# Two attentions re-tiled: one 32-partition lane per image, scores over 17 keys, keys and values placed per head ahead of time

**Profile.** One profiled execution on the slowest core, in us unless ns is written; L12 is line 12 of the kernel. 1 busy time (PEld: TensorE's weight loads), 2 busy tenths in 40 slices (PEclk: granted clock), 3 DMA queues, 4 the chain that ended last, 5 costly groups with the idle time before them and its releaser, 6 DMA issues. The chain is left out here.

```text
span 941.7 us, 16237 instructions
## 1 busy us (share of the span) xinstructions
PE 748.6 (80%) x5345; PEld 641.0 (68%) x5346; DVE 543.9 (58%) x992; ACT 507.5 (54%) x964; POOL 522.1 (55%) x407
## 2 busy tenths in 40 slices
PE   5999999999999026988888977869788754999930
PEld 4888888888887025888888865655566644899930
DVE  3899999999997034444544449961777530222223
ACT  1777777777777213555455538825485203555510
POOL 4577777777775157777777608940488252000044
PEclk9999999999999558999999999988979756999975
DMA  9745458745875666555555572000000251111112
GB/s 222 204 136 136 136 152 223 212 131 160 227 202 215 173 178 170 157 154 158 151 152 155 140 249 93 2 1 1 1 1 1 81 167 48 53 47 53 49 50 69
DMA packets 81497, 115.58 MB, mean 123 GB/s; under 512 B 11049, under 2 KB 61298, under 8 KB 81074
## 3 DMA queue, kind: packets, MB, share of 16 engines
q1 hardware_dynamic: 70066, 81.85, 30.7%
q0 software_dynamic: 11392, 33.24, 12.5%
HBM read 91.76 MB, written 23.30 MB: 122 GB/s over the span
## 5 line engine op out<-in xcount | busy, mean ns | idle before, releaser
L544 PE MATMUL psum<-power,tT 128*128 128x192 f32 x864 | 157.5, 337 | 67.7 <-DVE tT L647 67.2
L544 PEld LDWEIGHTS psum<-power,tT 128*128 128x128 f32 x864 | 143.4, 195 | 79.2 <-issue 41.1
L285 PE MATMUL ps<-dft,fold 112*112 112x97 f32 x1536 | 170.3, 265 | 19.5 <-POOL fold L252 11.2
L285 PEld LDWEIGHTS ps<-dft,fold 112*112 112x112 f32 x1536 | 164.5, 180 | 28.2 <-DVE folded L357 15.3
L490 POOL DMA_INDIRECT rows<-power_table,rank_row x144 | 144.3, 1002 | 70.1 <-issue 42.7
L259 POOL TENSOR_TENSOR ss<-uv 97x388 f32<-97x388 f32 x96 | 119.4, 1265 | 77.9 <-ACT uv L325 77.9
L593 ACT ACTIVATE scaled<-rows,swaps 128x384 f32<-128x384 f32 x144 | 80.5, 607 | 118.2 <-DMA rows<-power_table,rank_row 112.2
L647 DVE SCALAR_TENSOR_TENSOR tT<-rows,swaps,scaled 128x384 f32<-128x384 f32 x144 | 83.0, 618 | 100.9 <-ACT scaled L593 96.6
L252 POOL TENSOR_TENSOR fold<-img 112x896 f32<-112x896 f32 x48 | 101.9, 2123 | 13.3 <-DMA img<-in_x 7.7
L357 DVE TENSOR_TENSOR folded<-ps,far 112x388 f32<-112x388 f32 x192 | 98.5, 554 | 18.2 <-ACT far L313 18.2
L374 DVE TENSOR_TENSOR uv<-ps,odd 97x388 f32<-97x388 f32 x192 | 98.6, 554 | 14.3 <-ACT odd L318 12.8
(11 more groups left out here) (141 smaller groups left out, 1064.6 us busy)
## 6 DMA issues: line engine op xcount, KB each, us to landing
img<-in_x SPq DMA_DIRECT2D x48, 784.0 KB, 5.2
power_table<-power SPq DMA_DIRECT2D x16, 576.0 KB
power<-in_w_tok SPq DMA_DIRECT2D x3, 1728.0 KB, 10.4
power_table<-power SPq DMA_DIRECT2D x1, 4656.0 KB
power<-in_w SPq DMA_DIRECT2D x8, 579.0 KB, 8.4
power<-in_w SPq DMA_DIRECT2D x4, 1152.0 KB, 10.8
rows<-power_table,rank_row POOLq DMA_INDIRECT x144, 3.1
expert_inputs<-zeros SPq DMA_DIRECT2D x1, 2304.0 KB, 18.2
```

What stands on the lines that cost most here:

```text
L285: last = pe.matmul(ps1[0:HALF, j % 2, i, col:col + FREQ], fold[:, j // UPG % FOLD_RING, part, x0:x0 + HALF], dft[:, part * FREQ:(part + 1) ...
L544: last = pe.matmul(ps[:, q % 2, 0:DIM], points[:, j % SWAPPED, c, s].rearrange("p h b -> p (h b)"), wt[:, c, s, chunk, :], start=(chunk == ...
```

**Old kernel.**

- three runs: 945.91, 954.08, 954.78 us, median 954.08
- profiled execution: 943.5 us, span 941.7 us
- busy, share of the span: PE 80%, weight loads 68%, DVE 58%, ACT 54%, GpSimd 55%
- ring stage: table gathers on GpSimd (L490): 144 x 1.0 us, 70.1 us idle before them
- ring stage: DVE (L647): 83.0 us busy in 144 operations, 100.9 us idle before them, 96.6 of it waiting for ACT
- 580 to 600 us, inside the first attention's loop: PE 18.1, DVE 18.6, ACT 19.2, GpSimd 18.9 of 20 us busy, granted PE clock 1.00
- 700 to 720 us, inside the second one's: PE 17.2, DVE 17.2, ACT 16.2, GpSimd 17.4 of 20 us busy, granted PE clock 0.91
- expert weights: 8 loads of 579 KB (median 8.4 us to landing) and 4 of 1152 KB (10.8 us)
- end of the second attention, first expert row on PE: 743.2 us, 788.1 us

**Task.**

```python
# first attention (12 heads of 16; s = 17 tokens of one image)
scores = jnp.einsum('bqhd,bkhd->bhqk', q, k) / scale
scores = jnp.where(causal, scores, -jnp.inf)
attn = jax.nn.softmax(scores, axis=-1)
out = jnp.einsum('bhqk,bkhd->bqhd', attn, v).reshape(b, s, H * HS)
return out @ W_proj + b_proj
...
h = _layernorm(h + attention)
...
# second attention, then the experts
h = _layernorm(x, ln1_g, ln1_b)
qkv = h @ qkv_w.T
attn = jax.nn.softmax(jnp.einsum('bhnd,bhmd->bhnm', q, k) * scale, axis=-1)
a = jnp.einsum('bhnm,bhmd->bhnd', attn, v)
a = a.transpose(0, 2, 1, 3).reshape(b, n, d)
x = x + a @ proj_w.T + proj_b
h2 = _layernorm(x, ln2_g, ln2_b)
```

**Modification.** Eight units of 8 images replace the 11 groups. An image has a lane of 32 partitions (17 of them its queries), four lanes make 128 partitions, and two such sets lie side by side, so that a unit is 128 partitions x 24 (set, head) x 17 keys = 408 elements. Keys are multiplied by a head mask once for all tokens (`k_own`); values are projected by image, spread over 6 x 17 rows by a matmul (`own_values`) and multiplied by a head mask (`place_v`), all before the first scores. The subtraction moves from GpSimd to DVE; the division by the sum now follows the value product; the result is transposed back. Only the first attention adds a mask. In the ring stage ACT copies the queries and DVE places the keys. The first expert weights share memory with the placed keys and are loaded after the last scores of the second attention.

```diff
 HEADS, HEAD = 12, 16
-SLOT = 32
 KH = DIM // 2
+HPH = HEADS // 2
+UI = 8
+UT = UI * SEQ
+AUNITS = BATCH // UI
+LANES = 4
+LANE = P // LANES
+HS = HPH * SEQ
 SCALE = HEAD ** -0.5
 EXPERTS, HIDDEN, TOPK = 8, 768, 2
 HT = HIDDEN // P
...
-    tok = np.arange(TG)
-    own = tok[:, None] // SEQ == tok[None, :] // SEQ
-    causal = own & (tok[:, None] >= tok[None, :])
-    masks = np.stack([np.where(m, 0.0, -1e30) for m in (causal, own)], 1).astype(np.float32)
+    lane, key = np.arange(P) % LANE, np.arange(SEQ)
+    causal = np.where((lane[:, None] >= key[None, :]) | (lane[:, None] >= SEQ), 0.0, -1e30).astype(np.float32)
+    spread = (lane[:, None] == np.arange(HS)[None, :] % SEQ).astype(np.float32)
+    own_v = (np.arange(HS)[:, None] // SEQ == np.arange(DIM)[None, :] // HEAD % HPH).astype(np.float32)
     n = np.arange(P)
     e = np.arange(EXPERTS)
...
-        def batch_qk(b, j):
+            act.activation(batchT[0:KH, j % 2, :, 0:n], part, ACT.Copy).then_inc(batch_set, 1)
+
+        def batch_q(b, j):
             cls_batch = isinstance(b, int) and b == 0
             first, count = (0, 1) if cls_batch else (2 * b - 1, 2)
             n = count * BATCH
             act.wait_ge(batch_mm, b + 1)
-            for t in range(4):
-                last = act.activation(by_position(qk, first, count)[:, t], ps[0:KH, 3, t * P:t * P + n].rearrange(
-                    "p (s b) -> p s b", b=BATCH), ACT.Identity, bias=W["bqk"][:, t:t + 1])
-            last.then_inc(qk_out, 1)
+            part = ps[0:KH, 3, 0:2 * P].rearrange("p (h n) -> p h n", h=2)[:, :, 0:n]
+            act.activation(by_position(q_all, first, count), part.rearrange("p h (s b) -> p h s b", b=BATCH), ACT.Copy
+                           ).then_inc(q_out, 1)
...
+        def batch_k(b, j):
+            cls_batch = isinstance(b, int) and b == 0
+            first, count = (0, 1) if cls_batch else (2 * b - 1, 2)
+            n = count * BATCH
+            dve.wait_ge(batch_mm, b + 1)
+            for h in range(2):
+                part = ps[0:KH, 4, h * P:h * P + n].rearrange("p (s b) -> p s b", b=BATCH)
+                last = dve.tensor_tensor(by_position(k_own[:, h], first, count),
+                                         part[:, None, :, :].to_broadcast([KH, HPH, count, BATCH]),
+                                         W["own"][:, :, None, None].to_broadcast([KH, HPH, count, BATCH]), ALU.mult)
+            last.then_inc(k_out, 1)
+
...
 
-    sizes = [4 * HEADS * TG, 2 * HEADS * TG, 4 * HPH * TG]
-    at = [sum(sizes[:n]) for n in range(4)]
+    sizes = [AUNITS // 2 * UI * DIM, 2 * 2 * DIM, 4 * 2 * HEADS * SEQ, 2 * LANES * P, 2 * 2 * DIM]
+    at = [sum(sizes[:n]) for n in range(6)]
+    v_half = lambda buf: buf.rearrange("p (u g r e) -> p u r g e", u=AUNITS // 2, g=2, r=LANES)
     return {
...
-        "k_own": space[0:KH, at[2]:at[3]].rearrange("p (r a h t) -> p r a h t", r=2, a=2, h=HPH),
-        "v": sb("v", [TG, TGROUPS, HEADS, SLOT]),
-        "mx": sb("mx", [TG, 4, HEADS]),
-        "rs": sb("rs", [TG, 4, HEADS]),
+        "v_own": [v_half(space[0:HS, at[0]:at[1]]), v_half(sb("v_own", [HS, sizes[0]])[:])],
+        "v": space[:, at[1]:at[2]].rearrange("p (r n) -> p r n", r=2),
+        "s": space[:, at[2]:at[3]].rearrange("p (r h t) -> p r h t", r=4, t=SEQ),
+        "pT": space[0:HS, at[3]:at[4]].rearrange("p (r n) -> p r n", r=2),
+        "o": space[:, at[4]:at[5]].rearrange("p (r h d) -> p r h d", r=2, d=HEAD),
+        "mx": sb("mx", [P, AUNITS, 2 * HEADS]),
...
+
+    X_BANK, QK_BANK, V_BANK, OWN_BANK = 0, 1, 3, 4
+    SCORE_BANK, TURN_BANK, VALUE_BANK, BACK_BANK = 0, 2, 4, 6
 
...
+    def by_units(parts, tile_part=None):
 
 
         tiles = 0
...
...
                 if lag <= t < G + lag:
                     f(t - lag)
             if tile_part and t >= G + 2:
-                while tiles < TT and (t == G + 5 or (output_groups(tiles) <= t - 6 and tiles < 3 * (t - G - 1))):
+                while tiles < TT and (t == G + 3 or output_units(tiles) <= t - 4):
                     tile_part(tiles)
                     tiles += 1
 
-    def output_groups(t):
-
-        return min(G, -(-(t + 1) * P // TG))
+    def output_units(t):
+
+        return min(G, -(-(t + 1) * P // UT))
+
+    def image(u, g, r):
+        return (u * 2 + g) * LANES + r
 
...
+        else:
+
+            sp.wait_ge(sc_mm, G)
+            for e in range(EXPERTS):
+                sp.dma_start(W["w1_buf"][:, e], W["w1"][:, e]).then_inc(W["w1_in"], 16)
...
-        def subtract_max(g):
-            pool.wait_ge(maxed, g + 1)
-            pool.tensor_tensor(s[:, g % 4], s[:, g % 4], mx[:, g % 4, :, None].to_broadcast([TG, HEADS, TG]),
-                               ALU.subtract).then_inc(less, 1)
-
-        def share_out(g):
-            pool.wait_ge(summed, 2 * (g + 1))
-            pool.tensor_tensor(s[:, g % 4], s[:, g % 4], rs[:, g % 4, :, None].to_broadcast([TG, HEADS, TG]),
-                               ALU.mult).then_inc(shared_out, 1)
-
-        by_groups([(4, share_out), (2, subtract_max)])
...
         def projections(c):
             pe.wait_ge(xT_done, 2 * (c + 1))
             for t in range(4):
-                n = c * 4 + t
-                at_least(pe, qk_done, n - QK_BANKS + 1)
+                at_least(pe, qk_act, (3 * c, 3 * c, 3 * c + 1, 3 * c + 2)[t])
+                if t == 1:
+                    at_least(pe, k_dve, c)
                 for h in range(2):
-                    last = pe.matmul(psum[0:KH, 2 + n % QK_BANKS, 0:TC], W["wqk"][:, h, t * KH:(t + 1) * KH],
+                    last = pe.matmul(psum[0:KH, QK_BANK + t % 2, 0:TC], W["wqk"][:, h, t * KH:(t + 1) * KH],
                                      xT[0:KH, h, c * TC:(c + 1) * TC], start=(h == 0), stop=(h == 1))
                 last.then_inc(qk_mm, 1)
 
-        def project_v(g):
-            at_least(pe, v_done, g - 1)
-            for h in range(2):
-                last = pe.matmul(psum[0:TG, 6 + g % 2, 0:DIM], xT[0:KH, h, g * TG:(g + 1) * TG],
-                                 W["wv"][:, h, :], start=(h == 0), stop=(h == 1))
+        def project_v(u):
+            if L1:
+                pe.wait_ge(xT_done, 2 * min(NC, -(-((u + 1) * UT + LANE) // TC)))
+            at_least(pe, v_out, u)
+            for g in range(2):
+                for h in range(2):
+                    rows = KH if L1 else KH + h
+                    for r in range(LANES):
+                        first = image(u, g, r) * SEQ
+                        last = pe.matmul(psum[r * LANE:(r + 1) * LANE, V_BANK, g * DIM:(g + 1) * DIM],
+                                         xT[0:rows, h, first:first + LANE], W["wv"][0:rows, h, :],
+                                         start=(h == 0), stop=(h == 1))
             last.then_inc(v_mm, 1)
+
+        def own_values(u):
+            pe.wait_ge(v_out, u + 1)
+            at_least(pe, v_done, u)
+            for g in range(2):
...
+                for r in range(LANES):
+                    lane = slice(r * LANE, r * LANE + SEQ)
+                    last = pe.matmul(psum[0:HS, OWN_BANK + r, g * DIM:(g + 1) * DIM], W["spread"][lane, :],
+                                     v[lane, u % 2, g * DIM:(g + 1) * DIM], start=True, stop=True)
+            last.then_inc(own_mm, 1)
 
         if L1:
             x_transposes(0)
-            for c in range(NC):
-                if c + 1 < NC:
-                    x_transposes(c + 1)
-                projections(c)
+            projections(0)
+            x_transposes(1)
+            project_v(0)
+            project_v(1)
+            own_values(0)
+            projections(1)
+            own_values(1)
+            x_transposes(2)
+            project_v(2)
+            project_v(3)
+            own_values(2)
+            project_v(4)
+            own_values(3)
+            projections(2)
+            own_values(4)
+            first_v = 5
         else:
-
             pe.wait_ge(W["pad_set"], 1)
+            pe.wait_ge(W["ones_set"], 1)
+            qk_complete(pe)
+            first_v = 0
+        for u in range(first_v, G):
+            project_v(u)
+            if u > first_v:
+                own_values(u - 1)
+        own_values(G - 1)
         qk_complete(pe)
-        for g in range(G):
-            project_v(g)
-
-
-        def scores(g):
-            pe.wait_ge(k_ready, g + 1)
-            at_least(pe, masked, g)
-            for n in range(4):
-
-                last = pe.matmul(scores_psum[:, n, :], qk[:, n // 2, g * TG:(g + 1) * TG],
-                                 k_own[:, g % 2, n // 2, n % 2 * 3:n % 2 * 3 + 3, :].rearrange("p h t -> p (h t)"),
-                                 start=True, stop=True)
+
+
+        def scores(u):
+            at_least(pe, less, u - 1)
+            for g in range(2):
+                for h in range(2):
+                    for r in range(LANES):
+                        first = image(u, g, r) * SEQ
```

(276 more changed lines are left out.)

104 lines of the change are left out of this document (47 added, 57 removed).

**Outcome.** Slower: a run takes 2.0% more time than it did.

The changed kernel took 966.63 us (median of 10 runs, 963.61 to 972.2), the kernel before 945.94 us beside it: a ratio of 1.0201, 95% interval 1.0168 to 1.0234. It is slower, where 931 us was predicted. (The 931 us were 954.08, the median of the first three runs, less 23; as a ratio that is 0.976.) The profiled execution has a span of 963.0 us, 21.3 more than before.

A forecast was written before the change was run, and what follows sets the result against it. The prediction took the in-order queues of ACT, DVE and GpSimd, not PE, as the loops' limit. Loops -60, prologues +36 and ring work +1 gave -23 us: 931 us, range 914 to 947.

The forecast's parts named there:

- a placement unit: Value placement ahead of the scores: 3 us per unit, eight times, with DVE placing 1.8 us and PE spreading about 1.0.
- a round of a loop: In each attention's new softmax loop: about 5.6 us per round, eight rounds, with PE needing about 2.8 us.
- The lane and projection costs: PE costs read from the earlier profile: 24 value passes 0.94 us, 0.039 each; 0.33 us per 384 columns.
- 44 us per loop: Each attention's softmax loop, with fill, drain and output projection, takes 44 us: 30 saved, twice.
- the second prologue becomes 42 us: Second attention, ahead of its scores: 26.6 us becomes about 42, keys, projections and values partly overlapped: +15 us.
- the first prologue was 5 us: First attention, ahead of its scores: about 5 us before the change, growing to 26: +21 us.
- both old loops took 73.9: Old softmax loops, first scores to last residual addition: 73.9 us read for the second attention, assumed for the first.
- lanes overlap: Value passes on PE: lanes run at once, 0.039 us per pass, where 102 columns alone would cost 0.087.
- if they did not, the time would be 1,035 us: Strongest way to slower: 0.16 us per 192-column pass, prologues +110 us, loops saving only 28; slower by over 1%: chance 0.07.
- the key work moves to DVE: Ring stage: work on keys moves to DVE, which has slack there, costing +1 us.
- the later expert weights hide: After the second attention's scores: later expert weight loads hide behind the softmax tail and routing; no time added.

**Why the prediction was wrong.**

The forecast was 23 us less: each of the two softmax loops 30 us shorter, the prologues ahead of them (from the first value projection, or the end of the normalisations, to the first scores) longer by 21 and 15 us for the placement of the values, and 1 us more in the ring stage. The kernel took 2% more.

The main cause of the loss is TensorE's clock. In the first attention's value placement it stood at 0.50 of 2.4 GHz for 37 us, in the new loops at 0.53 to 0.68; the old loops had run at 0.95 and 0.91. With filler matmuls added, whose results nothing reads and which fill PE's waits, the clock was 1.00 in most of these stretches, and the same kernel took 943.9 us instead of 966.6, a ratio to the kernel before of 0.994 instead of 1.020. That is the whole loss. Filler cut into 32-column lanes did the same (945.1 us), and 12 filler matmuls ahead of the first value projection alone gave 957.1 us.

What goes ahead of the fall is a wait of PE. Before the value placement PE sat idle for 3.05 us until DVE had placed the last keys; the granted clock went from 0.96 to 0.50 there and did not return for the eight units of the placement, though PE had hardly a gap. With that wait moved behind the first projections, and nothing else changed, a unit took 2.93 us instead of 4.27 and the kernel 954.3 us. Two things limit this. Four of the ten executions of that kernel took 962.9 to 965.5 us all the same, at a lower mean clock than the other six, so the loss can come without the long wait; no trace shows how. And in two other kernels with the same wait (the one with ACT's order changed, and one with filler in the middle of the placement) the clock stayed at 1.00 through it and through the first unit's projections, and fell at the next pause, of 0.97 us. In the loops PE waits 1.3 to 2.4 us a round for scores, mask, maximum, exponent and ACT's copy. With the copy of an older unit put ahead of the exponent in ACT's queue, the kernel took 943.8 us: by my estimate some 10 us from the shorter chain, and some 12 us from the clock, which was at 1.00 in much of these loops. Why the clock rose there is not shown. The edits were not combined, so whether the forecast gain can be had is open.

The Trainium skill, page "TensorE: Matmul & The Clock Gate", Part 1, says that the array runs at 1.2 or 2.4 GHz and that activity releases the lower state. The two levels agree with the rows here (scores of one unit 1.59 and 0.91 us). The second part does not, if PE's busy time in the profile is that activity: from 556 to 589 us PE was busy for 30.96 of 33 us and the clock stayed at 0.50.

Point by point:

- Forecast: a placement unit (the values of 8 images projected, spread and masked) takes 3 us, a round of a loop (from one unit's scores to the next one's) 5.6. Right at the full clock (2.94 and, in the first loop, 5.29 us), wrong in the kernel as it ran (4.26 and 6.84 us). The lane and projection costs came from rows of stretches at a high clock, and the sum took that clock along, with no term for it, into stretches that the change had just filled with new waits. This step failed: 11.9 us in the first prologue and 6.0 + 5.3 us in the loops, 23.2 of the 44.3 us between the forecast of -23 and the measured +21.3 us.
- Forecast: 44 us per loop, with fill, drain and output projection. Mis-sized: 54.2 and 48.4 us even with filler. Eight rounds of 5.6 us are 44.8 us already, so the sum left the rest no room. In the first loop of the filler kernel the first to the last scores took 613.85 - 580.53 = 33.3 us and the drain behind them (the last values, the output projection, the residual additions) 634.68 - 613.85 = 20.8 us; the changed kernel's own drain took 19.7, the old one's about 21 (608.1 to 629.5). In the drain DVE also does the statistics and normalisation of the first tiles between the last residual additions. Together 14.6 us.
- Forecast: the second prologue becomes 42 us. It took 48.5 us, 6.5 more, and 48.7 with filler. The filler did not change the clock of this stage, which averaged 0.92 in both kernels: the first 16 projections of queries and keys took 8.25 and 8.50 us, later ones 5.40, so I estimate that the low clock has some 3 us of the 6.5. PE is busy for 39.97 of the 48.47 us; what sets the rest was not tried.
- Taken over: the first prologue was 5 us, and both old loops took 73.9. They were 10.7 and, the first loop, 69.9 us. The first row was cut by the edge of the window that it was read from, and the second figure was carried over. The two errors nearly cancel (-5.7 and +4.0).
- Forecast: lanes overlap, and if they did not, the time would be 1,035 us. They do: 32 passes of 192 columns took 1.51 us at the full clock, 0.047 us each, against 0.164 alone.
- Forecast: the key work moves to DVE, which has slack, +1 us. The ring stage did hide it, except for the last pair: PE's start moved by 2.5 us, 1.6 of it because its wait grew from 1.42 to 3.05 us, and this is the wait behind which the clock fell.
- Forecast: the later expert weights hide. Right: from the last residual addition to the end the kernel needs 203.2 us, before 203.1.

**What to carry to other kernels.**

A cost read from a row at the full clock is safe only where the change leaves PE as closely fed as it was there: a placement unit took 2.94 us at 1.00 and 4.26 at 0.50. Price each new wait of PE twice, once as itself and once as the work at the lower clock that may follow it. Look first for the wait that starts a long stretch of small matmuls: here 3 us of it, moved and not removed, were worth about 11 in six of ten executions. When a softmax loop shrinks, order each in-order queue so that the older unit's copy does not stand behind the newest unit's exponent.

**What the hardware showed unexpectedly.**

- A stretch in which PE shows no gap can stay at half clock: 0.50 granted in the value placement of the changed kernel, where PE was busy without a gap from 555.2 to 585.1 us. With 24 full-size filler matmuls in the middle of it, 7.27 us of them, the clock went to 1.00, and the placement units behind them held it.
- It is not the lane shape alone: with lane filler in the first loop, where 128-column transposes also run, the granted clock fell to 0.50 near 588 us and was back at 1.00 from 592 us on. What in the placement (32-column projections, 17-row spreading) fails to raise the clock was not tried and stays open.
- A group of matmuls takes less than twice as long at half the clock: 16 spreading passes took 1.62 us at 0.50 and 0.91 us at 1.00, four 128-column transposes 1.09 and 0.65 us. The ends are modelled, so a part of this may be the profile's.
